# Attention: zero products open a head's sums, and its first product of values is split in two

**Profiler page.** How to read it: one execution, slowest core, us unless ns; L and a number is a source line. 1 busy time by engine, 2 the same in 40 slices (tenths; PEclk the granted TensorE clock), 3 DMA queues, 4 the chain that set the end, 5 groups by cost and what they waited for, 6 DMA issues and landing times. The chain is left out here.

```text
span 1616.7 us, 27621 instructions
## 1 busy us (share of the span) xinstructions
PE 1481.6 (92%) x10285; PEld 767.3 (47%) x10285; DVE 1356.7 (84%) x2454; ACT 935.5 (58%) x1763; POOL 296.0 (18%) x352
## 2 busy tenths in 40 slices
PE   7999999999999999799997888877999969989699
PEld 2122222222222221488863333323888758869587
DVE  7999999999999998376656999997776658777686
ACT  3199999999999999532236666653332332222232
POOL 4200000000000000000015878873000200020000
PEclk8599999999999999899998999999999979999799
DMA  3341100000000111000002222210000011300123
GB/s 112 131 127 34 34 27 25 25 25 25 25 25 25 31 38 40 1 1 1 1 1 70 66 68 72 67 66 13 2 1 1 1 47 60 107 1 1 54 86 100
DMA packets 41328, 66.13 MB, mean 41 GB/s; under 512 B 11444, under 2 KB 18661, under 8 KB 40490
## 3 DMA queue, kind: packets, MB, share of 16 engines
q1 hardware_dynamic: 41194, 64.37, 12.9%
HBM read 56.68 MB, written 6.75 MB: 39 GB/s over the span
## 5 line engine op out<-in xcount | busy, mean ns | idle before, releaser
L908 DVE TENSOR_REDUCE row_max<-ps 128x1 f32<-128x1024 f32 x512 | 583.3, 1212 | 13.3 <-PE ps L693 13.3
L814 ACT ACTIVATE probs<-ps 128x512 f32<-128x512 f32 x944 | 505.8, 596 | 55.1 <-PE ps L708 37.8
L693 PE MATMUL ps<-k_stack,q_stack 48*128 48x512 bf16 x1024 | 323.1, 402 | 10.9 <-DVE row_max L908 6.6
L634 PE MATMUL ps<-probs,v_head 128*16 128x256 f32 (+1 forms) x3800 | 314.3, 403 | 5.8 <-issue 5.8
L708 PE MATMUL ps<-q_stack,k_stack 51*128 51x512 bf16 x944 | 287.0, 384 | 0.7
L1440 PE MATMUL ps<-s_hc,ident 128*128 128x512 f32 x256 | 139.8, 632 | 48.5 <-DVE s_hc L1713 43.5
L693 PEld LDWEIGHTS ps<-k_stack,q_stack 48*128 48x128 bf16 x1024 | 60.2, 95 | 256.6 <-DVE row_max L908 240.4
L1087 ACT ACTIVATE x_gate<-ps 128x512 f32<-128x512 f32 x128 | 76.5, 599 | 182.1 <-PE ps L125 182.0
L1365 POOL TENSOR_TENSOR s_dbx<-s_dx,s_b_rows 128x512 f32<-128x512 f32 x128 | 159.6, 1273 | 36.4 <-DVE s_h L1704 35.9
L1704 DVE TENSOR_TENSOR_SCAN s_h<-ps,s_state,s_dbx 128x512 f32<-128x512 f32 x128 | 156.7, 1264 | 4.6 <-POOL s_dbx L1365 2.8
L634 PEld LDWEIGHTS ps<-probs,v_head 128*16 128x16 f32 x3800 | 62.6, 94 | 202.0 <-issue 100.4
(11 more groups left out here) (351 smaller groups left out, 1941.9 us busy)
## 6 DMA issues: line engine op xcount, KB each, us to landing
s_b_rows<-s_b_dram SPq DMA_DIRECT2D x64, 256.0 KB, 3.1
y_spread<-y_probs_dram SPq DMA_DIRECT2D x128, 128.0 KB, 3.0
q_stack<-q_parts_dram SPq DMA_DIRECT2D x30, 96.0 KB
k_stack<-k_parts_dram SPq DMA_DIRECT2D x30, 96.0 KB
w_w<-w_dram SPq DMA_DIRECT2D x1, 2048.0 KB, 7.6
q_stack<-q_parts_dram SPq DMA_DIRECT2D x30, 64.0 KB
k_stack<-k_parts_dram SPq DMA_DIRECT2D x30, 64.0 KB
o_dram<-o_sb SPq DMA_DIRECT2D x60, 32.0 KB
```

The lines of the kernel that those rows point to most:

```text
L634: last = nc.tensor.matmul(core.ps[32 * c:32 * c + VROWS, O_BANK, cut], v_head[buf][:, kt, :], probs[:, m % RING, c * CH:(c + 1) * CH][:, cut],
L693: last = nc.tensor.matmul(core.ps[:, 2 * b + r, :], qst[buf][0:KROWS, u * P:(u + 1) * P], kst[buf][0:KROWS, key:key + CH], start=True, sto ...
L814: nc.scalar.activation(probs[:, us % RING, c * CH:(c + 1) * CH], core.ps[:, S_BANK + n % S_RING, :], ACT.Exp).then_inc(exp_done, 1)
L908: nc.vector.tensor_reduce(mx[:, head % 2, u, b:b + 1], core.ps[:, 2 * b:2 * b + 2, :], mybir.AxisListType.XY, ALU.max).then_inc(max_done, 1)
```

**Old kernel.**

- median of 3 runs: 1617.62 us (1616.97 to 1617.71)
- the profiled execution's own time: 1618.38 us
- its span in the trace: 1616.7 us
- TensorE busy: 1481.6 us (92%)
- VectorE busy: 1356.7 us (84%)
- ScalarE busy: 935.5 us (58%)
- in 300 to 600 us: TensorE, VectorE, ScalarE busy: 293.78, 296.64, 280.92 us

**Reference program.**

```python
def _L0_attn_a_ref(x, Wk, Wq, Wv, Wu, bu):
    ...
    keys = x @ jnp.triu(Wk).T
    queries = x @ jnp.tril(Wq).T
    values = x @ Wv.T
    ...
    dot = jnp.einsum('bqhs,bkhs->bhqk', queries, keys) * scale
    att = jax.nn.softmax(dot, axis=-1)
    out = jnp.einsum('bhqk,bkhs->bqhs', att, values).reshape(b, t, e)
    return out @ Wu.T + bu
```

**Modification.** Where the products are split (`of > 1`), the first unit of a head now begins with four products of zeros (bf16, 16 output rows x 512 columns each, one for each column group) that carry `start=True`. Every product of values then adds to them, and the first unit is split into two halves like the others. The last 22 of the 256 units, which come after the slots, call `weigh_values` without a split, as before.

```diff
@@ weigh_values
                     pe.wait_ge(exp_done, 4 * m + 4)
+                    if of > 1 and kt == 0:
+                        for c in range(NC_):
+                            nc.tensor.matmul(core.ps[32 * c:32 * c + VROWS, O_BANK, :], idle[:, 0:VROWS], idle[:],
+                                             start=True, stop=False)
                 width = CH // of
                 cut = slice(part * width, (part + 1) * width)
                 for c in range(NC_):
                     last = nc.tensor.matmul(core.ps[32 * c:32 * c + VROWS, O_BANK, cut], v_head[buf][:, kt, :],
                                             probs[:, m % RING, c * CH:(c + 1) * CH][:, cut],
-                                            start=kt == 0, stop=kt == NT - 1 and part == of - 1)
+                                            start=kt == 0 and of == 1, stop=kt == NT - 1 and part == of - 1)
@@ slot
                     if scores:
                         score(c)
-                    if values and (gs - LAG_V) % NT == 0:
-                        if c == 1:
-                            weigh_values(j * BODY + gs - LAG_V)
-                    elif values and c % 2:
+                    if values and c % 2:
                         weigh_values(j * BODY + gs - LAG_V, c // 2, 2)
```

**Forecast.** VectorE's row maxima were taken to bound the heads, with one 0.38 us gap each to shorten. Zeros and a half (0.82 us) replacing 0.98 us save 0.16 us in 15 heads, 2.4 us: 1615.2 us, range 1613.6 to 1617.8.

**After the run.** The kernel needs nearly the same time, 0.2% less.

| | kernel before | changed kernel |
|---|---|---|
| median | 1616.97 us (11 runs, 1615.52 to 1618.33) | 1613.19 us (11 runs, 1611.51 to 1616.56) |
| ratio | 1 | 0.998, 95% interval 0.9971 to 0.9989 |
| the same pair in a later series | 1616.67 us (27 runs) | 1615.43 us (10 runs), ratio 0.9989, 0.998 to 0.9999 |
| span of the profiled execution | 1616.7 us | 1611.2 us |
| one head at full clock | 36.98 us | 36.75 us |

The change makes the kernel faster by 0.1 to 0.2%: 3.8 us by the medians of the first series, 1.2 us by those of the second, and the two intervals overlap. The two profiled executions lie further apart than the medians (1618.38 us before, 1612.90 after), so the traces show the difference larger than it is in the middle of the runs.

The account below looks back on a forecast made before the run.

Parts of the forecast that it names:

- VectorE's maxima pace the heads: In the fifteen heads the change reaches, twenty row maxima on VectorE run without a gap in 22.71 us, 1.136 us each.
- its one gap of 0.38 us per head: VectorE's wait for TensorE's scores, where the undivided product stands; expected to shrink from 0.38 to about 0.22 us.
- The bound of 14 x 0.38: All gaps in the heads that the change can close, about 5.4 us; nothing else of it was to shorten the path.
- the four products of zeros run side by side, for 0.26 us: At a head's first product, zeros in four column groups: 0.23 us together, with issue 0.26 us.
- The serial rival: Zeros run one after another, 0.92 us; first part 0.50 us longer, 1625.1 us; slower by over 0.2% had chance 0.14.
- the first part becomes 0.16 us shorter: TensorE's work before a head's next score product: 0.56 + 0.26 = 0.82 us instead of 0.98.
- the issue allowance for the zeros: A little more for issuing the four products of zeros: 0.26 us counted instead of 0.23 us.
- the second half opens no second gap: After the second half TensorE needs 1.10 us against VectorE's 1.136; a milder rival had this 0.04 us margin missing, no own chance.
- The sum, 15 x 0.16 = 2.4 us: Gain over fifteen heads, giving 1615.2 us; 2.9 us if the zeros cost no issue at all.

**Why the time fell, and where the prediction was right and wrong.**

The main cause is the shorter first part of each head. At a head's first product of probabilities and values, the next score product waited 0.98 us behind the undivided product; with zeros and a half it waits 0.22 + 0.54 = 0.76 us. VectorE, whose row maxima pace the attention, waits 0.15 us per head instead of 0.38, and a head takes 36.75 us instead of 36.98. Two runs isolate it. With the first product left whole and the zeros put ahead of it, a head took 37.18 us (gap 0.58) and the kernel was 3.9 us slower; with the product split and no zeros an undisturbed head took 36.55 us, with no gap. So the split is worth 0.43 us in a head, and the zeros cost 0.20. A second effect, the place of the program's blocks, is of like size in the profiled pair; it is the last point below.

Point by point:

- That VectorE's maxima pace the heads, and that its one gap of 0.38 us per head is what the change can shorten in the heads: right. The run of twenty maxima kept its 22.71 us, and nothing in the heads shortened but the gap. The bound of 14 x 0.38, said to be about 5.4 us, is 5.3, and it was not the whole: without the gap a head is 0.43 us shorter, and the end of the attention shortened as well.
- That the four products of zeros run side by side, for 0.26 us: right in kind, 0.22 us measured. The serial rival (0.92 us, 1625.1 us in all) did not occur. The Trainium skill, "TensorE: Matmul & The Clock Gate", section "Part 3: Packing small matmuls — row/col tiling", says that products in different column tiles run concurrently, with about 4 ns more for each further tile. The 0.22 us for four here agrees.
- That the first part becomes 0.16 us shorter: mis-sized, it was 0.22 us. The half took 0.54 us instead of 0.56, and the issue allowance for the zeros was not needed.
- That the second half opens no second gap: right at full clock, where there was none in any head of the changed kernel from the third on. It failed in the first head, whose first product ran at half TensorE clock (granted 0.50 until 82 us): there TensorE is the slower one, the waits came to 1.13 + 0.72 us where one of 1.57 us had been, and the head was 0.36 us longer. Part of that may be the clock's: it came back later than in the kernel before (granted 0.54 against 0.71 from 82 to 84 us). With TensorE's program shifted and the products as before, it came back sooner (0.88), and the same wait was 1.40 us and not 1.57. How much of the 0.36 us this is stays open.
- The sum, 15 x 0.16 = 2.4 us, took all fifteen heads as equal. In the trace eleven heads gained 0.23 us each, two 0.17 and 0.20, and the first two lost 0.36 and 0.65 us: with 0.19 us of an earlier start 2.06 us in all. That the sum came near these 2.06 us is partly luck: a larger gain in each head met losses that I hadn't counted.
- The time: 1615.2 us was predicted with a range of 1613.6 to 1617.8. The median was 1613.19 in the first series and 1615.43 in the second, where the kernel before took 1616.97 and 1616.67. The first lies 0.4 us below the range and the second inside. The forecast was counted from 1617.62 us, the median of three runs. As a gain, it said 2.4 us, and 3.8 and 1.2 us were measured, one above and one below. The same kernel ran between 1611.5 and 1616.8 us from one execution to the next, and no run tells why.
- What the prediction left out altogether: the change makes TensorE's program longer, and so moves the moments at which 16 KB blocks of it are loaded by DMA. A head's row maxima are stored to DRAM and loaded back; where a block is under way between the store and the load, the maxima come back late, and TensorE may wait. In the profiled kernel before, this struck the last head: 1.33 us of idle time, then about four microseconds at a granted clock of 0.57, and a tail (the stretch from the last head's maxima to the first instruction behind the attention) of 52.92 us. In the changed kernel it struck the second head (0.37 us of wait on VectorE), and the tail was 51.64 us. Shifting the program of the kernel before by 60 instructions, with its products as they were, gave the same 51.64 us, but struck another head, and that kernel took 1617.41 us against 1617.09, no less than before. In the profiled pair these 1.28 us come on top of the 2.06 us gained ahead of the tail.

The split without zeros took 1615.1 us, no better than the change, although its undisturbed heads are shorter, as blocks hit most heads' maxima there, the last head's too (2.52 us idle, clock 0.50, tail 54.29 us). With its program shifted it took 1609.57 us. That the blocks which struck are TensorE's is shown by these shifts, which touch TensorE's program alone: the block at the last store moved from 0.3 us before it to 2.2 us before it in the kernel before, and from 1.9 us behind it to 2.2 us before it in the split. How a block delays the store on the queues is not shown; the runs show only that the two coincide, and that the delay goes when the block is moved.

**What to carry to other kernels.**

Where two engines alternate with a margin of some hundredths of a microsecond, look for the one place per period where the pacing engine waits, and measure the work that stands ahead of it: a piece moved from there to a place with slack is worth its own length, up to the gap, and what the move costs in the same place is to be taken off. When a change of some tenths of a per cent in an unrolled program comes out other than its own stretch says, compare the unchanged stretches of the two traces first, and the moments at which program blocks are loaded. Shifting the program by a few idle instructions tells such an effect from the change itself, and can be worth more than the change: 5.6 us here against 1.2 to 3.8.

**What the runs showed of the hardware.**

- The time from the issue of a small store (4 issues, 3 KB each) to that of the load which waits for it is stretched when one of TensorE's 16 KB program blocks is on the DMA queues. In the eight traces there are 120 such pairs from the second head on. In 47 a block started between 0.55 us before the store and the load, and they took 2.90 to 4.75 us; the other 73 took 2.74 to 2.78 us. In a head such a delay costs nothing as long as it leaves the load in time: with 3.77 and 3.97 us a head of the split without zeros took 36.55 us, with 4.25 and 4.35 us 36.83 and 36.88 us. The Trainium skill, "Runtime: NRT & Kernel Launch", section "Instruction fetch mechanics", says that a sequencer fetches its program in 16 KiB blocks through a DMA queue of its own, and that the cost of crossing a block is mostly hidden. The traces agree with the blocks and show a cost on another transfer, and behind it up to 2.52 us of TensorE's idle time, where 0.66 us was the least.
- Idle times of TensorE of 1.33 and 2.52 us in the tail were followed by a fall of the granted clock from 1.00 to 0.50 (1.2 GHz) for some three microseconds; one of 0.66 us was not.
- With the product split and no zeros, the second half of a head's first product carries no start flag. The Trainium skill, "PSUM — Partial Sum Buffer", section "PSUM: the matmul accumulator", says that the flag clears the has-written bits of the whole bank in the quadrants written, and that a product without the flag overwrites where the bit is clear. By that rule the zeros do no work; no time here can show the rule, only that the zeros cost 0.20 us in a head.
